# Half of the output projection's columns summed early over heads 0 to 11, and a new order of the last stretch

## The chip, the cores and the metric

The kernel runs on the 8 cores of one Trainium2 chip, all with the same program and with their own rows. The metric is the device time of the slowest core in microseconds (us), in whole executions.

## The reference

One post-layernorm block on x of shape 4 x 4096 x 2048. Attention with 16 heads of 128: q, k and v are x times three 2048 x 2048 weights, the scores are not scaled, the softmax goes over all 4096 keys, and its result is multiplied by wo. Then x1 = layernorm(x + attention). Then a router: logits x1 Wr^T + br over 8 experts, the best expert is taken with its softmax weight, and its pair of matrices (2048 to 64 to 2048) is applied, divided by 64. The result is layernorm(x1 + expert output).

## The kernel before, in words

Each core owns 2048 query rows (half of one batch entry) and computes keys and values for all 4096. The engines (PE for matmuls, DVE, ACT, POOL, and SP, which only issues DMAs) each have their own list of instructions, written out in order by loops over a common turn number `s`; semaphores tie them together. There is no planner: the order in each list is the schedule.

**Projections.** A job is one 128 x 512 (K, Q) or 512-column (V) product over 16 chunks; one chunk is a unit, four matmuls in strips of 32 output partitions (`in_strips`, L505 is the matmul, called by `project`). Head 0's jobs come first; then, during the 64 turns of head h, PE also runs the units of head h+1, spread evenly (`turn_units`). Heads 1 to 12 still carry part of the V products (288 to 336 units in 64 turns); heads 13 to 15 have K and Q alone, 192 units, run in the turns of heads 12 to 14. In the turns of head 15 there is nothing left to project. ACT moves each finished job out of PSUM (`evacuate`).

**Turns.** There are 1024 turns, 64 for each head. A turn is 32 queries in four strips against 1024 keys each: PE's scores (L545) into one of two PSUM halves, DVE's row maximum (`maximum`, L823), ACT's exponential (`exponent`, L718), then ten and eleven turns later POOL's scaling (`rescale`, L355) and DVE's transpose (`flip`, L852), and PE's product with V (`values`) up to 27 turns (`VLAG`) later. PE may start the scores of turn s once the exponential of turn s-2 is done. Finished heads go from `ost` through DRAM (`adram`, by SP) and come back as `AO`, 512 query rows at a time (`outputs`, L421).

**DMA.** Plain loads and stores are issued by SP in its order; loads that convert f32 to bf16 (all weights, and the residual x) are issued by POOL. K and Q need x again in each head: SP reloads it from `xbf` (L433), 512 KB at a time. The output weights `WO` are loaded by POOL 8 turns into head 15 (`WO_TURN`, L361), four loads of 2048 KB as written.

**Output.** For 16 tiles of 128 rows and 4 column groups there are 64 output groups `n`, each of 16 matmuls (`out_project`, L592), with two PSUM halves: group n waits until DVE has added group n-2 to the residual (`add_residual`, L862). The first `NIN` = 13 groups run between turns, six matmuls a turn from turn NSTEP-9 on, and the other 51 in the last stretch.

**The last stretch.** For j = -1 to 15, PE runs some output groups (`step_units`), turns the routed hidden values of tile j (`m_turned`, L636), turns x1 of tile j+1 (`x1_turned`, L627), runs the router and the hidden product (`hidden`, L650 and L653), and the experts' outputs in four column groups (`expert_out`, L667), two of them in each call. In a step with three groups PE's order is: group, group, `m_turned(j)`, group, `expert_out(j, 0)`, `x1_turned(j+1)`, `expert_out(j, 2)`, `hidden(j+1)`; a fourth group follows `x1_turned`. DVE's list in step j is: `route(j)` (L905 to L920), `add_residual` of two groups, variances, the third group, `norm1` of a finished tile, `add_experts(j, 0)`, `add_experts(j, 2)` (L929), `norm2(j-1)` (L884 to L898). ACT's list is: `route_exp(j)` (L774), `row_sums(j-1, 1)` (L744, L746), `m_place(j)` (L769), `root` (L751), `x1_place(j+1)` (L761), `row_sums` of the finished tile.

Of the kernel before, what the change touches and what calls it, by code (L numbers as in the profile page):

```python
# [14 lines left out]
NQ = 2048  # L15
H = 16
# [10 lines left out]
def build_nc():  # L27
# [17 lines left out]
    adram = nc.dram_tensor("adram", [H, 128, NQ], BF16)  # L45
# [28 lines left out]
    WO = big1  # L74
    AO = [big3[:, 0:8192], big2[:, 0:8192], big2[:, 8192:16384], big3[:, 0:8192]]
# [55 lines left out]
    sWO = [sem("wo%d" % g) for g in range(4)]  # L131
    sAO = [sem("ao%d" % g) for g in range(4)]
# [31 lines left out]
    jobs, job_no, job_bank, prev_user, last_job = [], {}, [], [], {}  # L164
    units = [[] for _ in range(H + 1)]
    v_group = [[] for _ in range(4)]
    for hp in range(H):
        for t in [tile_at(hp, pos) for pos in range(8)]:
            tile = [("K", hp, t, 0)] + ([("Q", hp, t, 0)] if t < 4 else []) + [("V", hp, t, i) for i in v_parts(hp, t)]
            first = len(jobs)  # L170
            for item in tile:
                p = len(jobs)
                job_no[item] = p
                jobs.append(item)
                if hp == 0:
                    job_bank.append(first_banks[p % 7])
# [6 lines left out]
            last_job[hp, t] = len(jobs) - 1  # L183
            if hp == 0:
                units[0] += [(p, 4 * r + k) for r in range(4) for p in range(first, len(jobs)) for k in range(4)]
            else:
                units[hp] += [(p, k) for p in range(first, len(jobs)) for k in range(16)]
    NJ0 = last_job[0, 7] + 1
    end_job = [last_job[hp, tile_at(hp, 7)] for hp in range(H)]
    last_kq = [max(p for p, (kind, q, t, i) in enumerate(jobs) if q == hp and kind != "V") for hp in range(H)]  # L190
# [15 lines left out]
    def turn_units(s):  # L206
        hp = s // 64 + 1
        n = len(units[hp])
        return [units[hp][u] for u in range(n) if u * 64 // n == s % 64]

    def turn_jobs(s):
        return [p for p, k in turn_units(s) if k == 15]

    OFIRST, ORATE, NIN = NSTEP - 9, 6, 13

    def out_turn(n):
        return OFIRST + (16 * n + 15) // ORATE
# [25 lines left out]
    for s in range(NSTEP):  # L243
        for p, k in turn_units(s):
            kind, hp, t, i = jobs[p]
            if p != last_job[hp, t] or k % 4 != 3:
# [3 lines left out]
    WO_TURN = NSTEP - 64 + 8  # L250
# [30 lines left out]
    with nc.Block() as block:  # L281
        @block.gpsimd
        def _(eng):
# [73 lines left out]
            def residual(i):  # L357
                eng.dma_start(TA[i % NA], xres.ap()[i, :, :]).then_inc(sRX[i % NA], 16)  # L358

            def wo(g):  # L360
                eng.dma_start(WO[:, g * 8192:(g + 1) * 8192], woch.ap()[g, :, :]).then_inc(sWO[g], 16)  # L361

            for s in range(NSTEP + PLAG):
# [4 lines left out]
                for hp, t, r in reload_after.get(s - 1, ()):  # L368
                    reload(hp, t, r)
                if s == WO_TURN:  # L370
                    eng.wait_ge(sPJ, len(jobs))
                    eng.wait_ge(sS, NSTEP - 64)
                    eng.wait_ge(sVD[0], 16 * 24)
                    eng.wait_ge(sVD[1], 16 * 24)
                    wo(0)
                    residual(0)
                    wo(1)
                    residual(1)
                    wo(2)
                    wo(3)  # L380
# [7 lines left out]
                if s >= PLAG:  # L388
                    rescale(s - PLAG)
            eng.wait_ge(sDN, NRB)  # L390
            eng.dma_start(wrtb, WrTd.ap()[:, :]).then_inc(sLdG, 16)
            eng.wait_ge(sS, NSTEP)
            residual(2)
# [13 lines left out]
        def _(eng):  # L407
# [5 lines left out]
            def store(G):  # L413
                eng.wait_ge(sO, G + 1)
                eng.dma_start(adram.ap()[G // 4, :, (G % 4) * 512:(G % 4 + 1) * 512],
                              ost[G % 2][:, :]).then_inc(sOS[G % 2], 16)

            def outputs(g):
                G = NG - 4 + g
                eng.wait_ge(sOS[G % 2], 16 * (G // 2 + 1))  # L420
                eng.dma_start(AO[g].rearrange("p (h q) -> p h q", h=16),  # L421
                              dap(adram, g * 512, [[NQ, 128], [128 * NQ, 16], [1, 512]])).then_inc(sAO[g], 16)
# [48 lines left out]
            for s in range(NSTEP):  # L471
# [10 lines left out]
                if u == 0 and 0 <= G < NG - 3:  # L482
                    store(G)
            eng.wait_ge(sAV, NG - 4)
# [17 lines left out]
        def _(eng):  # L502
# [6 lines left out]
            def project(p, k):  # L509
# [9 lines left out]
                if kind == "V":  # L519
                    if (hp, t, i) == (0, 0, 0) and k % 4 == 0:  # L520
                        eng.wait_ge(sWV0[k // 4], 16)
                    if hp and k == 0 and v_no[jobs[p]] % 32 == 0:
                        eng.wait_ge(sWV, 16 * (v_no[jobs[p]] // 32))
                x = XB[place_of(hp, t)][:, k * 512:(k + 1) * 512]
# [56 lines left out]
            def out_project(n, dc):  # L581
                i, g = n // 4, n % 4
                if dc == 0:
# [6 lines left out]
                    if n > 1:  # L590
                        eng.wait_ge(sR1, n - 1)
                mm = eng.matmul(psD[:, (n % 2) * 512:(n % 2 + 1) * 512],  # L592
                                AO[i // 4][:, dc * 512 + (i % 4) * 128:dc * 512 + (i % 4 + 1) * 128],
                                WO[:, g * 8192 + dc * 512:g * 8192 + (dc + 1) * 512],
                                start=(dc == 0), stop=(dc == 15))
# [5 lines left out]
            for s in range(NSTEP + VLAG):  # L601
# [9 lines left out]
                for q in range(ORATE * (s - OFIRST), min(ORATE * (s - OFIRST + 1), 16 * NIN)) if s >= OFIRST else ():  # L611
                    out_project(q // 16, q % 16)
# [60 lines left out]
            for j in range(-1, 16):  # L673
# [3 lines left out]
                for k, n in enumerate(ns):  # L677
                    for dc in range(16):
# [15 lines left out]
        @block.scalar  # L694
        def _(eng):
            def evacuate(p):
                kind, hp, t, i = jobs[p]
                eng.wait_ge(sPJ, p + 1)
                if kind == "V":
# [119 lines left out]
        def _(eng):  # L819
# [36 lines left out]
            def add_residual(n):  # L856
                i, g = n // 4, n % 4
                eng.wait_ge(sOP, n + 1)
                if g == 0:
                    eng.wait_ge(sRX[i % NA], 16 * (i // NA + 1))  # L860
# [181 lines left out]
```

## Time and profile before

| | us |
|---|---|
| runs shown | 2647.26 and 2964.18 (median 2805.72) |
| the profiled execution | 2650.16 |
| its span on the slowest core (core 4) | 2648.6 |
| spans of the 8 cores | 2628.4 to 2648.6 |
| busy in the span: PE, DVE, ACT, POOL | 2492.3, 2090.3, 1663.6, 1400.5 |
| granted clock of core 4 | 0.987 of full speed |

The span runs from the first to the last instruction of the slowest core; the profiled execution's own time lies 1.6 us above it. Busy time is an average over stages with different limits, so the rows below are taken stage by stage.

### The profile page before, as it was taken

Reading aid. Unit: us, or ns where it says so; the run is one execution under the profiler, and the core shown is the slowest. Engines: PE = TensorE matmul, PEld = TensorE weight load, DVE = VectorE, ACT = ScalarE, POOL = GpSimd, SP = SyncE. Lnnn points to the kernel's source line nnn. Section 1 sums busy time; section 2 is a strip of 40 time slices with the busy share of each in tenths; the row PEclk is TensorE's granted clock in tenths of the full one; section 3 lists DMA queues with packets and bytes.
Section 4 is the critical chain, followed back from the end, with each engine's and each line's share of the span. In section 5 each row is a group of like instructions: output and inputs, shape, how many; then the busy total and the mean of one; then the engine's idle time right before and its main releaser. Section 6 shows DMA issues by size and latency. Waiting matters only on the chain.

```text
span 2648.6 us, 105026 instructions; the slowest of 8 cores (2628.4 to 2648.6 us)
## 1 busy us (share of the span) xinstructions
PE 2492.3 (94%) x42048; PEld 1419.0 (54%) x42048; DVE 2090.3 (79%) x3136; ACT 1663.6 (63%) x2962; POOL 1400.5 (53%) x1885
## 2 busy tenths in 40 slices
PE   6998999999999999998999999999998967999995
PEld 4554576666556665655666666554444422344442
DVE  0018999899889999998899999999999999355554
ACT  1126666666667666666676667667676766356665
POOL 3006666666666666666566666667776776100000
PEclk9999999999999999999999999999999999999997
DMA  9978453524462435245625352444254262822211
GB/s 157 168 190 203 115 155 99 163 72 142 117 207 80 151 103 167 79 141 134 200 71 158 103 152 94 138 155 142 74 161 149 88 120 66 171 81 72 72 61 76
DMA packets 122736, 334.09 MB, mean 126 GB/s; under 512 B 10512, under 2 KB 59792, under 8 KB 115088
## 3 DMA queue, kind: packets, MB, share of 16 engines
q1 hardware_dynamic: 109440, 260.22, 29.3%
q0 software_dynamic: 12816, 67.15, 15.2%
q8 instruction: 340, 5.57, 0.9%
q14 instruction: 140, 1.15, 0.2%
HBM read 335.75 MB, written 58.72 MB: 149 GB/s over the span
## 4 chain that ended last, share of the span: by engine, by line
PE 83%; issue 6%; DVE 5%; DMA 3%; ACT 2%; POOL 1%; DVEq 0%; ACTq 0%; SPq 0%; POOLq 0%
PE psP L505 35%; PE psO L505 16%; PE psS L545 15%; PE psD L592 8%; DVE row_stats L823 3%; PE psS L505 3%; PE psE L667 2%; PE psH L653 2%; DMA big<-xbf 1%; DMA big<-wv 1%; ACT big L718 1%; DVE big L852 1%; PE psX L505 1%; PE psT L627 0%; POOL pb L355 0%
## 5 line engine op out<-in xcount | busy, mean ns | idle before, releaser
L823 DVE TENSOR_REDUCE row_stats<-psS 128x1 f32<-128x1024 f32 x1024 | 1241.5, 1212 | 342.4 <-PE psS L545 304.1
L505 PE MATMUL psP<-big 128*32 128x512 bf16 x18432 | 1224.9, 380 | 28.2 <-issue 17.4
L718 ACT ACTIVATE big<-psS,row_stats 128x1024 bf16<-128x1024 f32 x768 | 855.7, 1114 | 471.8 <-DVE row_stats L823 468.8
L355 POOL TENSOR_SCALAR big<-big,row_stats,rden 128x1024 bf16<-128x1024 bf16 x768 | 913.7, 1194 | 1.4 <-issue 1.0
L505 PEld LDWEIGHTS psP<-big 128*32 128x32 bf16 x18432 | 598.4, 100 | 341.1 <-issue 44.6
L545 PE MATMUL psS<-big 128*32 128x512 bf16 x8192 | 669.1, 381 | 64.4 <-ACT big L718 39.5
L505 PE MATMUL psO<-big 128*32 128x512 bf16 x8576 | 709.3, 392 | 6.3 <-issue 6.2
L852 DVE STREAM_TRANSPOSE big<-big 128x512 f32<-128x512 f32 x768 | 545.1, 710 | 1.4 <-POOL big L355 0.9
L545 PEld LDWEIGHTS psS<-big 128*32 128x32 bf16 x8192 | 256.1, 95 | 319.2 <-issue 187.0
L337 POOL TENSOR_TENSOR row_stats<-least,row_stats 128x4 f32<-128x4 f32 x256 | 50.9, 199 | 669.8 <-DVE least L830 669.8
L718 ACT ACTIVATE pb<-psS,row_stats 128x1024 bf16<-128x1024 f32 x256 | 285.1, 1114 | 176.0 <-DVE row_stats L823 175.4
L505 PEld LDWEIGHTS psO<-big 128*32 128x32 bf16 x8576 | 288.3, 97 | 193.2 <-issue 28.3
L355 POOL TENSOR_SCALAR pb<-pb,row_stats,rden 128x1024 bf16<-128x1024 bf16 x256 | 304.6, 1195 | 0.4 <-issue 0.4
L592 PE MATMUL psD<-big 128*128 128x512 bf16 x1024 | 232.6, 379 | 0.0
L852 DVE STREAM_TRANSPOSE big<-pb 128x512 f32<-128x512 f32 x256 | 181.5, 709 | 3.4 <-POOL pb L355 3.0
L592 PEld LDWEIGHTS psD<-big 128*128 128x128 bf16 x1024 | 96.5, 98 | 121.0 <-issue 13.0
L718 ACT ACTIVATION_READ_ACCUMULATOR big<-psS,row_stats 128x1 f32 x768 | 148.7, 194 | 0.0
L708 ACT CAST big<-psP 128x512 bf16<-128x512 f32 x184 | 106.3, 577 | 47.1 <-PE psP L505 47.1
L505 PE MATMUL psS<-big 128*32 128x512 bf16 x1664 | 103.1, 389 | 23.0 <-DMA big<-xch 17.2
L862 DVE TENSOR_TENSOR big<-psD,big 128x512 bf16<-128x512 f32 x52 | 35.6, 685 | 87.7 <-PE psD L592 87.7
L505 PEld LDWEIGHTS psX<-part,quad 128*32 128x32 f32 x2048 | 68.2, 110 | 63.6 <-issue 42.0
L358 POOL DMA_DIRECT2D big<-xres x13 | 7.1, 548 | 175.2 <-DVE big L898 112.8
(84 smaller groups left out, 1295.2 us busy)
## 6 DMA issues: line engine op xcount, KB each, us to landing
big<-xbf SPq DMA_DIRECT2D x336, 512.0 KB, 4.9
big<-xch POOLq DMA_DIRECT2D x40, 512.0 KB, 58.1
xbf<-big SPq DMA_DIRECT2D x32, 512.0 KB, 8.0
big<-vdram SPq DMA_DIRECT2D x16, 1024.0 KB, 7.3
big<-wkq POOLq DMA_DIRECT2D x15, 1024.0 KB, 11.0
vdram<-rs SPq DMA_DIRECT2D x48, 256.0 KB, 4.0
adram<-ost SPq DMA_DIRECT2D x64, 128.0 KB, 3.8
big<-woch POOLq DMA_DIRECT2D x4, 2048.0 KB, 39.1
```

The lines of the kernel that those rows point to most:

```text
L337: eng.tensor_tensor(below[:, b:b + 4], least[:, (R % 2) * 4:(R % 2) * 4 + 4], negm[:, b:b + 4], ALU.subtract).then_inc(sBE, 1)
L355: eng.tensor_scalar(p, p, fch[:, b:b + 1], rden[:, b:b + 1], ALU.mult, ALU.mult).then_inc(sRS, 1)
L505: mm = eng.matmul(out[32 * a:32 * a + 32, :], lhsT[:, 32 * a:32 * a + 32], rhs, start=start, stop=stop)
L545: mm = eng.matmul(psS[32 * a:32 * a + 32, (s % 2) * 1024 + j * 512:(s % 2) * 1024 + (j + 1) * 512], QB[h % 2][:, r * 32:(r + 1) * 32], key ...
L592: mm = eng.matmul(psD[:, (n % 2) * 512:(n % 2 + 1) * 512], AO[i // 4][:, dc * 512 + (i % 4) * 128:dc * 512 + (i % 4 + 1) * 128], WO[:, g * ...
L653: mm = eng.matmul(psH[:, :], XT[i % 2][:, mc * 128:(mc + 1) * 128], AT[:, mc * 512:(mc + 1) * 512], start=(mc == 0), stop=(mc == 15))
L667: mm = eng.matmul(psE[:, (yi % 2) * 512:(yi % 2 + 1) * 512], mT[i % 2][:, pair * 128:(pair + 1) * 128], BT[:, pair * 2048 + oc * 512:pair ...
L708: eng.copy(dst[:, t * 512:(t + 1) * 512], job_bank[p]).then_inc(sPE, 1)
L718: eng.activation(PB[R % 4][:, c * 1024:(c + 1) * 1024], psS[:, (s % 2) * 1024:(s % 2 + 1) * 1024], AF.Exp, bias=negm[:, b + c:b + c + 1], ...
L823: eng.reduce_max(negm[:, b:b + 1], psS[:, (s % 2) * 1024:(s % 2 + 1) * 1024], axis=AX.X, negate=True).then_inc(sM, 1)
L852: eng.transpose(PT[G % 2].bitcast(F32).rearrange("p (b q) -> p b q", b=16)[:, :, beta * 32:(beta + 1) * 32], PB[R % 4][:, c * 1024:(c + 1) ...
L862: eng.tensor_add(a, psD[:, (n % 2) * 512:(n % 2 + 1) * 512], a).then_inc(sR1, 1)
```

## The change

1. `adram` is laid out by tiles of 128 rows, so a store of a finished piece of a head is four runs of 256 bytes per partition instead of one of 1024, and `outputs` reads runs of 4096 bytes.
2. 32 new jobs of kind "O" of 12 units each sum the heads 0 to 11 of one tile: 16 of them for column group 3 (5, 6 and 5 in the turns of heads 12, 13 and 14) and 16 for column group 2 (turns 9 to 49 of head 15). Their left operand comes from `adram` in 128 KB pieces of four heads, loaded by SP into a ring of 4, later 8 places. ACT moves each result to `PART`, POOL adds the residual x (`XPIECE`, loaded by SP as f32) and SP stores the sum to `rdram`.
3. The groups of columns 2 and 3 then need heads 12 to 15 alone, 4 matmuls instead of 16; a tile's groups are taken in the order of columns 0, 2, 1, 3. `NIN` becomes 16 and `OFIRST` NSTEP-4. `residual` reads its second half from `rdram`, as two DMAs.
4. Three quarters of WO's group 3 are loaded at turn 768 and of group 2 at turn NSTEP-63; the rest follows in POOL's order, group 0 at NSTEP-59 and group 1 at NSTEP-51.
5. In the last stretch `x1_turned(j+1)` goes ahead of `expert_out(j, 0)` and `hidden(j+1)` ahead of `expert_out(j, 2)`. The lists of DVE and ACT stay in the order above.

```diff
+            pos = place(hp, t)
+            if pos in {13: (3, 4, 5, 6, 7), 14: (1, 2, 3, 4, 5, 6), 15: (1, 2, 3, 4, 5)}.get(hp, ()):
+                item = ("O", hp, len(o_jobs), 3)
...
+    for i in range(16):
+        p = len(jobs)
+        o_jobs.append(p)
...
+        jobs.append(("O", H, i, 2))
+        units[H] += [(p, k) for k in range(12)]
...
+        first, turns = (9, 41) if hp == H else (0, 64)
+        return [units[hp][u] for u in range(n) if first + u * turns // n == s % 64]
...
-    OFIRST, ORATE, NIN = NSTEP - 9, 6, 13
+    OFIRST, ORATE, NIN = NSTEP - 4, 6, 16
+    def columns_at(n):
+        return [0, 2, 1, 3][n % 4]
+    def heads_left(n):
+        return range(16) if columns_at(n) < 2 else range(12, 16)
...
+    for o in range(32):
+        add_turn[o_end[o] + 2] = o
+        store_turn[o_end[o] + 4] = o
+        t = 12 * 64 + 3 if o == 0 else NSTEP - 63 if o in (16, 17) else o_end[o - (1 if o < 16 else 2)] + 4
+        xpiece_turn.setdefault(t, []).append(o)
...
+            def add_input(o):
+                eng.wait_ge(sPE, o_jobs[o] + 1)
+                eng.wait_ge(sRP[o % 2], 16 * (o // 2 + 1))
+                eng.tensor_tensor(PART[o], PART[o], XPIECE[o], ALU.add).then_inc(sPL, 1)
...
+            def load_piece(m):
...
+                eng.dma_start(RING[slot(m)].rearrange("p (h q) -> p h q", h=4),
+                              adram.ap()[i, :, 4 * third:4 * third + 4, :]).then_inc(sAP[slot(m)], 16)
+            def store_partial(o):
+                _, _, i, g = jobs[o_jobs[o]]
+                eng.wait_ge(sPL, o + 1)
+                eng.dma_start(rdram.ap()[i, :, (g - 2) * 512:(g - 1) * 512], PART[o]).then_inc(sPS[o % 2], 16)
...
+                if kind == "O":
+                    o = o_jobs.index(p)
+                    m = 3 * o + k // 4
+                    if k == 0 and o in (0, 16):
+                        eng.wait_ge(sWP[i], 16)
+                    if k % 4 == 0:
+                        eng.wait_ge(sAP[slot(m)], 16 * ((m // 4 if m < 48 else (m - 48) // 8) + 1))
...
+                if kind == "O":
+                    o = o_jobs.index(p)
+                    b = o - (1 if o < 16 else 2)
+                    if b >= (0 if o < 16 else 16):
+                        eng.wait_ge(sPS[b % 2], 16 * (b // 2 + 1))
+                    eng.copy(PART[o], job_bank[p]).then_inc(sPE, 1)
...
                     if k == 2:
+                        x1_turned(j + 1)
                         if j >= 0:
                             expert_out(j, 0)
-                        x1_turned(j + 1)
...
+                if j < 15:
+                    hidden(j + 1)
                 if j >= 0:
                     expert_out(j, 2)
-                if j < 15:
-                    hidden(j + 1)
```

## Rows read from the trace of the kernel before

**Rows 1.** Stretches of heads 11, 12 and the drain: busy us (instructions) of each engine

```profile
1632.20:1761.00 128.80, 128.31 (x2504) 79.20 (x2500) 120.63 (x161) 90.04 (x169) 85.10 (x114) 1.00 0.42 129
1761.00:1881.40 120.40, 110.95 (x1988) 51.67 (x1984) 115.45 (x161) 86.88 (x163) 87.20 (x117) 1.00 0.44 140
2243.90:2292.00 48.10, 48.10 (x362) 16.17 (x360) 20.02 (x40) 12.63 (x18) 16.83 (x21) 1.00 0.62 130
```

**Rows 2.** Stretches, DVE's maximum L823 alone: DVE busy (count), clock, DMA, GB/s

```profile
1309.40:1370.30 60.90, 38.89 (x33) 1.00 0.15 46
2122.90:2222.00 99.10, 63.75 (x54) 0.95 0.63 122
2222.00:2243.90 21.90, 11.31 (x11) 1.00 0.02 8
```

**Rows 3.** DMA issues of two stretches, 1236.7 to 1254.7 and 1777 to 1793: landing

```profile
big<-xbf SPq DMA_DIRECT2D x5, 512.0 KB, 18.7
...
big<-xbf SPq DMA_DIRECT2D x6, 512.0 KB, 4.9
```

**Rows 4.** Waits from 1236.7 to 1262: total us, times, longest

```profile
DVE row_stats L823 <- PE psS L545: 9.3, 3, 7.4
```

**Rows 5.** Landings of the four woch loads (L361), then of three ost stores (L415)

```profile
DMA to landing us min/median/max: 16.6/39.1/56.1
...
DMA to landing us min/median/max: 3.5/10.2/15.5
```

**Rows 6.** POOL's operations, from the costliest groups of the page

```profile
L355 POOL TENSOR_SCALAR big<-big,row_stats,rden 128x1024 bf16<-128x1024 bf16 x768 | 913.7, 1194 | 1.4 <-issue 1.0
L337 POOL TENSOR_TENSOR row_stats<-least,row_stats 128x4 f32<-128x4 f32 x256 | 50.9, 199 | 669.8 <-DVE least L830 669.8
```

**Rows 7.** Timeline of one step of the last stretch: start us, length us

```profile
2458.69 7.07 PE L592 MATMUL psD<-big 128*128 128x512 bf16 x32
2458.96 0.17 DVE L905 TENSOR_TENSOR row_stats<-psA,brs 128x8 f32<-128x8 f32 x1 [1.25 <-PE psH L653]
2459.47 1.28 ACT L774 ACT_TABLE_LOAD   x1 [4.03 <-DVE row_stats L908]
2461.07 1.89 ACT L744 ACTIVATE big<-big 128x2048 bf16<-128x2048 bf16 x1
2463.48 0.68 DVE L862 TENSOR_TENSOR big<-psD,big 128x512 bf16<-128x512 f32 x1
2464.96 0.19 ACT L746 ACTIVATION_READ_ACCUMULATOR big<-big 128x1 f32 x1
2465.60 0.39 PE L636 MATMUL psT<-identb,big 128*128 128x128 bf16 x4
2466.13 0.58 ACT L769 COPY big<-psT 128x512 bf16<-128x512 bf16 x1 [0.98 <-PE psT L636]
2467.15 1.28 ACT L751 ACT_TABLE_LOAD   x1 [0.44 <-DVE lnw L878]
2471.00 1.06 PE L627 MATMUL psT<-identb,rs 128*128 128x128 bf16 x16
2471.76 1.93 ACT L761 COPY big<-psT 128x1024 bf16<-128x1024 bf16 x2 [3.02 <-PE psT L627]
2472.29 1.89 PE L667 MATMUL psE<-big 128*128 128x512 bf16 x8 [0.24 <-DVE big L929]
2474.02 0.55 PE L650 MATMUL psA<-quad,big 128*128 128x8 bf16 x16
2475.55 1.35 DVE L898 TENSOR_SCALAR big<-big,lnw 128x2048 f32<-128x2048 bf16 x1 [0.18 <-DVE lnw L886]
2477.87 7.07 PE L592 MATMUL psD<-big 128*128 128x512 bf16 x32
```

**Rows 8.** Stretches of the last stretch: fifteen steps, then the end, all engines

```profile
2315.40:2622.65 307.25, 294.77 (x1773) 143.85 (x1770) 158.20 (x506) 187.76 (x236) 4.75 (x9) 0.98 0.24 70
2622.65:2648.60 25.95, 6.53 (x20) 2.33 (x20) 9.75 (x32) 11.73 (x15) 0.00 (x0) 0.67 0.28 117
```

**Rows 9.** DMA issues from 2268 to 2280, the second load of AO

```profile
big<-adram SPq DMA_DIRECT2D x1, 2048.0 KB, 24.2
```

More of the change, by code:

```diff
@@ L74, in build_nc @@
     WO = big1
+    spare = [WV[:, 6144 + i * 1024:7168 + i * 1024].bitcast(F32) for i in range(2)]
+    RING = [rs[:, i * 512:(i + 1) * 512] for i in range(4)] + [KB[0][:, i * 512:(i + 1) * 512] for i in range(8)]
+    halves_q = [QB[0][:, i * 1024:(i + 1) * 1024].bitcast(F32) for i in range(2)]
+    PART = [spare[0] if o < 16 else halves_q[o % 2] for o in range(32)]
+    XPIECE = [spare[1] if o < 16 else spare[o % 2] for o in range(32)]
     AO = [big3[:, 0:8192], big2[:, 0:8192], big2[:, 8192:16384], big3[:, 0:8192]]
@@ L131, in build_nc @@
     sWO = [sem("wo%d" % g) for g in range(4)]
+    sWP = {2: sem("wp2"), 3: sem("wp3")}
+    sAP, sAF = [sem("ap%d" % i) for i in range(12)], sem("apfree")
+    sRP, sPL, sPS = [sem("rp0"), sem("rp1")], sem("partial"), [sem("ps0"), sem("ps1")]
     sAO = [sem("ao%d" % g) for g in range(4)]
@@ L186, in build_nc @@
             else:
-                units[hp] += [(p, k) for p in range(first, len(jobs)) for k in range(16)]
+                units[hp] += [(p, k) for p in range(first, len(jobs)) for k in range(last_k(p) + 1)]
+    for i in range(16):
+        p = len(jobs)
+        o_jobs.append(p)
+        job_bank.append(first_banks[4 + p % 2])
+        prev_user.append(p - 2)
+        jobs.append(("O", H, i, 2))
+        units[H] += [(p, k) for k in range(12)]
     NJ0 = last_job[0, 7] + 1
     end_job = [last_job[hp, tile_at(hp, 7)] for hp in range(H)]
-    last_kq = [max(p for p, (kind, q, t, i) in enumerate(jobs) if q == hp and kind != "V") for hp in range(H)]
+    last_kq = [max(p for p, (kind, q, t, i) in enumerate(jobs) if q == hp and kind in "KQ") for hp in range(H)]
     uses = [(hp, tile_at(hp, pos)) for hp in range(H) for pos in range(8)]
@@ L369, in _ @@
                     reload(hp, t, r)
+                if s == 12 * 64:
+                    eng.wait_ge(sPJ, job_no[v_group[3][31]] + 1)
+                    wo(3, 0, 6144, sWP[3])
                 if s == WO_TURN:
[L371 to L375, printed above, removed]
+                    eng.wait_ge(sPJ, end_job[15] + 1)
+                    wo(2, 0, 6144, sWP[2])
+                if s == WO_TURN + 4:
+                    wo(2, 6144, 8192, sWO[2])
+                    wo(0, 0, 8192, sWO[0])
+                if s == WO_TURN + 12:
+                    wo(1, 0, 8192, sWO[1])
+                if s == o_end[31] + 3:
+                    eng.wait_ge(sPL, 32)
+                    wo(3, 6144, 8192, sWO[3])
+                if s == o_end[31] + 7:
+                    for p in range(2):
+                        eng.wait_ge(sPS[p], 16 * 16)
                     residual(0)
-                    wo(1)
                     residual(1)
-                    wo(2)
-                    wo(3)
+                if s == NSTEP + 1:
+                    eng.wait_ge(sS, NSTEP)
+                    residual(2)
                 R, c = s // 4, s % 4
@@ L677, in _ @@
                 for k, n in enumerate(ns):
-                    for dc in range(16):
+                    for dc in heads_left(n):
                         out_project(n, dc)
```

117 lines of the change are left out of this document (92 added, 25 removed).

## The prediction

> **What bounds the kernel now.** I read the trace by stages, first the stretches head by head, then the steps of the last stretch. Three limits follow one another.
>
> In a turn of a head the bound is DVE or PE, depending on how many projection units lie in it. With 5 units per turn (the turns of head 11) 64 turns take 128.8 us and PE is busy for 128.3 of them; with 3 units (head 12) they take 120.4 us, PE has 9 us to spare and DVE is busy for 115.5 [rows 1]. With 4.5 units (the second half of head 8) 32 turns take 60.9 us; with none (the first 55 turns of head 15) a turn takes 99.1/55 = 1.80; in that head's last 9 turns, with 6 output matmuls each, it takes 21.9/9 = 2.43 [rows 2]. So per turn: 1.80 at none, 1.88 at 3, 1.90 at 4.5, 2.01 at 5.
>
> The drain after the last scores is PE's alone: 48.1 us, all busy [rows 1]. The last stretch is PE's too, 294.8 busy of 307.3 us for fifteen steps [rows 8], and there the timeline of one step shows how narrow the cover is: the 32 matmuls of two output groups take 6.9 us, from 2458.69 to the transposes at 2465.60. Behind them DVE's routing runs from 2458.96 to 2463.48 and ACT's sums end at 2465.15 [rows 7].
>
> **The change part by part.** The sum is made against the profiled execution, 2650.2 us. It agrees with the lower of the two runs shown (2647.3); the median of 2805.7 lies between two runs far apart and is no base for a sum.
>
> *Early jobs in heads 12 to 14.* 60, 72 and 60 units more make 252 or 264 units, 3.9 to 4.1 per turn. Between 1.88 and 1.90 per turn that is 0.02 x 192 turns = +3 us (0 if DVE alone bounds; 12 if it already goes as the straight line from 3 to 5 units, 0.065 a unit). ACT's extra copies (5 or 6 in 64 turns) fit: it is busy for 87 of 120 us. POOL's 32 additions are in no row: the nearest are 0.2 us for a sum of 128x4 and 1.19 us for 1024 columns of one bf16 operand [rows 6]; I take 1.2, as width counts there. POOL has 33 us idle in head 12, and 16 additions in 41 turns of head 15 add 0.5 us per turn to its 1.36: it stays below 1.94, so 0 us. The Trainium skill (GPSIMD Engine Reference, Elementwise — side-by-side cycle accounting, and the table of measured times) gives 4497 ns for an f32 tensor_tensor of 2048 columns on GpSimd, by which a quarter would be an estimate of 1.1 us, and the sum would not move.
>
> *WO's group 3 at turn 768.* POOL's converting loads hold up SP's. Beside a 2048 KB one at the start of head 8, five reloads of x took 18.7 us instead of 4.9 [rows 3], and DVE stood 9.3 us for want of scores [rows 4]. Here it is 1536 KB, and the reloads land about 4 us sooner while the first use comes after 8 turns as there: +2 us (0 to 8).
>
> *Head 15, rate.* 192 units in 41 turns are 4.7 per turn, 1.94 against 1.80: +6. Five of the nine slow turns go, 5 x 0.63 = -3. Together +3.
>
> *Head 15, DMA.* This is the term I am least sure of. POOL issues 1536 KB at turn 961, 2560 KB at 965 and 2048 KB at 973. A 2048 KB load lands in 16.6 us and four with two residuals in 56 [rows 5], so 15 us for each: the first part is done 11 us after issue, at 14 to 16 us into the head (PE asks for it at turn 969, 16 us), the second by about 33, the third 15 us after turn 973. SP meanwhile has 8 pieces and 2 x-pieces to bring before turn 969, and then per job three pieces, one x-piece and one store, 128 rows each. Two such stores beside the WO loads took 10.2 and 15.5 us, 3.5 once they were over [rows 5]. If they queue so, hardly a piece lands before the converting loads pause at 33 us: PE, and with it all engines, stands from turn 969 on, some 16 us. Then turn 973 starts the next load; the ring's 8 pieces carry PE on, but ACT's copy of the third job waits for the store of the first, which ACT's order puts ahead of the exponentials: 8 us more. Sum +24. Below: 0 if small DMAs pass between the large ones and the ring's lead is enough; above: 55, when each job's five DMAs go one by one at 10 us until all 6144 KB are in. The range is wide because no row has so many of SP's DMAs beside a converting load.
>
> *Drain.* 208 matmuls less 54 ahead of the last scores were 154 in the drain; now 160 less 24 are 136: 18 x 0.23 (48.1/208 with the values' 54 units) = -4. The AO rows for group 16 are now wanted at the drain's end, 15 us sooner; that load took 24.2 us from 2268.7 on [rows 9], so 2292.9 against a need at about 2288 to 2292: +2 (0 to 5).
>
> *Step -1.* Four full groups become two of 16 and two of 4 matmuls: 24 x 0.216 (6.91/32) = -5.
>
> *Fifteen steps.* Here 312 matmuls are gone (47 full groups before; 22 full, 22 short now), 67 us of PE. How much is left depends on the routing. Count from the end of `hidden(j)` on PE. `expert_out(j-1, 2)` now comes next, but DVE's list has `add_experts(j-1, 2)` and `norm2(j-2)` before `route(j)`. From the start of those 8 matmuls at 2472.29 to the end of L898 at 2476.90 is 4.6 us [rows 7]. So routing starts at +4.6 instead of +0.3, and its 4.5 us (2458.96 to 2463.48) end at 9.1. PE has only 1.73 for the experts plus 20 matmuls, 4.3, until 6.0: it waits 3 us for `m_turned`. The third group waits for the first one's addition, behind the routing: it starts at 9.8. ACT: exponential at 4.6 + 2.1 = 6.7 (2458.96 to 2461.07), sums 4.1 until 10.8, `m_place` until 11.4, root until 13.1, `x1_place` 1.9. In a full-short-full step the third group ends at 13.3, x1's halves are turned at 14.2, placed at 16.0, and the hidden product of 3.85 (2474.02 to 2477.87) ends at 20.0. In a short-full-short step ACT's chain is the bound: placed at 15.0, end 19.0. With a fourth, short group 20.7. Before: 19.2 with three groups. In steps 12 and 13 x1 waits for a norm of the same step: 22.4 and 21.3; step 14, without groups, 19.9; step 0 and 1 lack the experts or norm2 ahead: 15.5 and 17.0. Sum: 15.5 + 17.0 + 4 x 20.0 + 4 x 19.0 + 2 x 20.7 + 22.4 + 21.3 + 19.9 = 293.5 against 307.3 [rows 8]: -14 (0 to -25, for errors of about 0.8 us a step).
>
> *The end* was 26 us from the last hidden product [rows 8]; the routing of tile 15 comes 4.3 later: +4.
>
> Tile 7's residual, issued after `norm2(0)`, is wanted some 8 us after; it may cost 1 us once.
>
> **Sum:** 3 + 2 + 3 + 24 - 4 + 2 - 5 - 14 + 4 = +15, so 2665 us. Both halves of the change give away what PE saves: the matmuls are taken out of a stretch where the routing then sets the pace, and put where transfers collide.
>
> **The rivals.** *A, the forecast:* loads collide and the routing binds, 2665, with its own range of 2645 to 2695. *B, the pieces come in time:* the term of 24 is near 0, 2641. For it: SP's DMAs have eight places of lead, about 13 us; against: rows 3 and 5. *C, slower by over 2%:* the place is turn 969 to the end of WO's loads; each job's five DMAs at 10 us or more, so nothing moves until the 45 us of converting loads are over, and ACT's wait for stores adds its own 10. Price 55 to 65 instead of 24, 2696 to 2706 and above with the upper ends in heads 12 to 14. It decides when more than about 60 us of standing time show in head 15. The Trainium skill (DMA: Bandwidth & Descriptors, Queues, rings and completion order, on arbitration) says that each DMA engine goes round its queue rows one packet at a time; by that rule each of the 8 rows that an engine has of a piece waits for a large packet, and the sum would be that of this rival. *D, faster by over 2%:* the reordering covers the routing as its order on PE suggests, PE's 67 us come off the steps instead of 14, the end costs nothing, and the loads do not collide: 2650 + 3 + 2 + 3 - 4 + 0 - 5 - 67 = 2582; with the collision 2606 to 2608, within 2%. Against it: DVE's list, which the change leaves alone. *E:* POOL falls behind with its additions, if one takes over 1.6 us (then 1.36 + 0.4 x 1.6 passes 1.94): at twice 1.19, 0.3 x 41 turns = 12 us, 2677.
>
> **How the numbers follow.** A 0.45, B 0.22, C 0.14, D 0.08 over 2% and 0.04 with the collision, E 0.07. 2% is 53 us, about what a measurement of this kernel can tell from no change. Faster 0.07, same 0.80, slower 0.13, as some of C and D stay within. The range leaves out D and the worst of C: 2622 (B with the low ends of the steps and of heads 12 to 14) to 2702.
>
> **What would show it.** *Right:* in head 15 PE stands at the first strips from the ring with a DMA `big<-adram` as releaser, and ACT's copy of a job waits for a store to rdram; pieces land in 10 us and more while woch loads run; heads 12 to 14 take 120 to 123 us. In the last stretch PE's L636 waits for DVE's L920 in each step, about 3 us, L905 starts over 4 us after the last L653, and the steps are 19 to 21 us long. *Wrong:* steps of 14 to 17 us, PE busy throughout (D); head 15 below 130 us (B) or above 180 (C); POOL without idle time in head 15 (E).

## The result and the profile after

The changed kernel takes 2698.9 us (median of 11 runs, 2695.8 to 2721.8). Against the kernel before on the same chip the ratio is 1.0189, with a 95% interval of 1.0149 to 1.0229: slower by 1.9%, clear of noise; whether by more than 2% stays open, as the interval holds 2%. (The median of 2667.8 shown for the kernel before holds disturbed runs that the ratio leaves out.) The predicted 2665 us lie 34 us below; the range of 2622 to 2702 holds the time, but the forecast was no measurable change, and there is one, and the forecast's own range (rival A, 2645 to 2695) ends 4 us short of it.

The page after: the busy line, and the shares of the chain that ended last.

```profile
PE 2489.9 (92%) x43200; PEld 1480.4 (55%) x43200; DVE 2099.7 (78%) x3136; ACT 1679.3 (62%) x2994; POOL 1449.9 (54%) x1935
...
PE 79%; DMA 7%; issue 6%; DVE 4%; ACT 2%; POOL 1%; DVEq 0%; SPq 0%; ACTq 0%; POOLq 0%
```

PE is busy as long as before. The 384 output matmuls that the short groups leave out (32 groups of 12) came back as the 1536 shorter ones of the early jobs, hence 43200 for 42048, and where the clock is low a matmul is busy for longer. DMA, 3% of the chain before, is now 7%.

The stretches after, slowest core: length, busy us of PE, weight loads, DVE, ACT and POOL, then granted clock, DMA share, GB/s. They are heads 12, 13, 14 and 15, then from the last scores to the first hidden product, the fifteen steps, the end.

```profile
1756.10:1884.50 128.40, 119.75 (x2228) 65.72 (x2224) 116.90 (x161) 88.66 (x166) 90.37 (x119) 0.99 0.62 173
1884.50:2009.00 124.50, 119.00 (x2278) 68.91 (x2280) 117.57 (x162) 90.30 (x169) 95.64 (x123) 1.00 0.60 175
2009.00:2136.20 127.20, 118.44 (x2232) 65.87 (x2228) 116.91 (x161) 88.47 (x165) 91.00 (x119) 0.99 0.49 150
2136.20:2286.00 149.80, 120.75 (x1979) 62.39 (x1972) 117.38 (x159) 86.40 (x160) 105.62 (x133) 0.90 0.77 172
2286.00:2355.00 69.00, 62.88 (x475) 22.83 (x474) 29.59 (x64) 26.98 (x35) 21.49 (x29) 1.00 0.76 149
2355.00:2665.35 310.35, 246.13 (x1453) 117.78 (x1452) 151.38 (x491) 181.96 (x231) 9.59 (x18) 0.91 0.27 70
2665.35:2695.70 30.35, 8.85 (x28) 3.16 (x26) 12.68 (x37) 11.74 (x15) 0.00 (x0) 0.67 0.26 105
```

Read against the slowest core before: head 12 is 128.4 us instead of 120.4 [rows 1], head 15 149.8 instead of 121.0, the steps 310.4 instead of 307.3 with 49 us less of PE in them (246.1 for 294.8), the end 30.4 instead of 26.0 [rows 8]. The sum of the prediction and what came of it, in us:

| stretch | predicted | measured |
|---|---|---|
| turns before head 12 | 0 | -4.9 |
| heads 12 to 14 | +5 | +18.2 |
| head 15 | +27 | +28.8 |
| last scores to first hidden product | -7 | -2.6 |
| fifteen steps | -14 | +3.2 |
| end | +4 | +4.4 |
| sum | +15 | +47.1 |

Head 15 after. First the waits on DMAs (us in total, times, longest). Then the DMAs from 2156 to 2169 us, while woch loads run: packets, MB and share of the engines' time of POOL's and of SP's queue, and the issues (count, size, median us to landing).

```profile
PE psP L628 <- DMA big<-adram: 8.3, 2, 5.2
...
ACT big L842 <- DMA rdram<-big: 8.0, 1, 8.0
...
PE psP L628 <- DMA big<-woch: 1.5, 1, 1.5
```

```profile
q0 software_dynamic: 154, 2.16, 98.5%
q1 hardware_dynamic: 98, 0.10, 2.7%
...
big<-woch POOLq DMA_DIRECT2D x1, 2048.0 KB, 18.7
big<-adram SPq DMA_DIRECT2D x6, 128.0 KB, 21.8
rdram<-big SPq DMA_DIRECT2D x1, 256.0 KB, 18.3
```

Each wait that was forecast is there: PE for WO, PE for pieces, ACT for a store, with a landing of 17 to 24 us for SP's small DMAs. It came later than forecast: the first eight pieces are issued at 2132 us, before POOL's load, and land in 4 to 9 us, so the stand at turn 969 is only 1.5 us and the rest follows when the ring is used up.

The step after, by its timeline (start us, length us): routing, PE's wait for it, and the next full group. The last two lines are the third group of step 0 and the experts in step 8, both behind a wait.

```profile
2432.63 1.67 PE L805 MATMUL psE<-big 128*128 128x512 bf16 x7
2434.14 4.48 PE L730 MATMUL psD<-big 128*128 128x512 bf16 x20
2436.93 0.16 DVE L1049 TENSOR_TENSOR row_stats<-psA,brs 128x8 f32<-128x8 f32 x1
2441.83 0.38 PE L774 MATMUL psT<-identb,big 128*128 128x128 bf16 x4 [3.21 <-DVE big L1064]
2442.27 3.61 PE L730 MATMUL psD<-big 128*128 128x512 bf16 x16
...
2362.13 5.16 PE L730 MATMUL psD<-big 128*128 128x512 bf16 x16 [1.81 <-DVE big L1006]
...
2527.15 2.87 PE L805 MATMUL psE<-big 128*128 128x512 bf16 x8
```

The routing starts 4.3 us after the hidden product ends and the experts' matmuls start, and PE waits 3.2 us for it. In this step the 16 matmuls behind the wait take 3.6 us. In others they do not: 5.2 us at 2362 and 5.0 at 2605, the experts' eight 2.9 at 2527 instead of 1.9 [rows 7]. The granted clock of the steps is 0.91 of full speed against 0.98 before [rows 8]: PE stood, and what follows runs for a while at the lower of its two levels.

### The profile page after: what moved, and what is told of

Read it like the earlier page. It is cut to its first block, busy times and chain, and to the rows that moved or that the text cites. A ratio compares the mean times of both kernels' runs of the same rounds, so it can differ in the third digit from the quotient of the medians.

```text
span 2695.7 us, 108076 instructions; the slowest of 8 cores (2670.4 to 2695.7 us)
## 1 busy us (share of the span) xinstructions
PE 2489.9 (92%) x43200; PEld 1480.4 (55%) x43200; DVE 2099.7 (78%) x3136; ACT 1679.3 (62%) x2994; POOL 1449.9 (54%) x1935
## 4 chain that ended last, share of the span: by engine, by line
PE 79%; DMA 7%; issue 6%; DVE 4%; ACT 2%; POOL 1%; DVEq 0%; SPq 0%; ACTq 0%; POOLq 0%
PE psP L628 37%; PE psO L628 17%; PE psS L682 14%; PE psD L730 3%; PE psS L628 3%; PE psE L805 2%; PE psH L791 2%; DMA big<-adram 1%; DMA vdram<-rs 1%; DVE row_stats L967 1%; DMA big<-wv 1%; PE psX L628 1%; DMA big<-xbf 1%; DMA big<-rdram 1%; DVE big L1064 1%
## 5 line engine op out<-in xcount | busy, mean ns | idle before, releaser
L967 DVE TENSOR_REDUCE row_stats<-psS 128x1 f32<-128x1024 f32 x1024 | 1244.9, 1216 | 370.9 <-PE psS L682 331.3
L628 PE MATMUL psP<-big 128*32 128x512 bf16 x19200 | 1263.1, 381 | 40.0 <-DMA big<-xbf 16.9
L628 PEld LDWEIGHTS psP<-big 128*32 128x32 bf16 x19200 | 634.6, 100 | 356.1 <-issue 56.1
L682 PEld LDWEIGHTS psS<-big 128*32 128x32 bf16 x8192 | 272.3, 95 | 248.8 <-issue 99.4
L628 PEld LDWEIGHTS psO<-big 128*32 128x32 bf16 x8576 | 295.6, 98 | 182.8 <-issue 23.5
L730 PE MATMUL psD<-big 128*128 128x512 bf16 x640 | 160.7, 402 | 8.4 <-DVE big L1006 5.2
L628 PE MATMUL psS<-big 128*32 128x512 bf16 x1664 | 101.0, 387 | 20.6 <-DMA big<-xch 15.3
L730 PEld LDWEIGHTS psD<-big 128*128 128x128 bf16 x640 | 61.5, 102 | 95.5 <-issue 36.1
L1073 DVE SCALAR_TENSOR_TENSOR big<-psE,big 128x512 bf16<-128x512 f32 x52 | 35.7, 691 | 76.4 <-PE psE L805 76.1
## 6 DMA issues: line engine op xcount, KB each, us to landing
adram<-ost SPq DMA_DIRECT2D x64, 128.0 KB, 4.2
```

Of the source, the lines that this page charges most:

```text
L628: mm = eng.matmul(out[32 * a:32 * a + 32, :], lhsT[:, 32 * a:32 * a + 32], rhs, start=start, stop=stop)
L682: mm = eng.matmul(psS[32 * a:32 * a + 32, (s % 2) * 1024 + j * 512:(s % 2) * 1024 + (j + 1) * 512], QB[h % 2][:, r * 32:(r + 1) * 32], key ...
L730: mm = eng.matmul(psD[:, (n % 2) * 512:(n % 2 + 1) * 512], AO[i // 4][:, (i % 4) * 2048 + dc * 128:(i % 4) * 2048 + (dc + 1) * 128], WO[:, ...
L967: eng.reduce_max(negm[:, b:b + 1], psS[:, (s % 2) * 1024:(s % 2 + 1) * 1024], axis=AX.X, negate=True).then_inc(sM, 1)
L1073: eng.scalar_tensor_tensor(a, psE[:, (yi % 2) * 512:(yi % 2 + 1) * 512], 1.0 / 64.0, a, ALU.mult, ALU.add).then_inc(sX2, 1)
```

## The experiments

Stage times below are medians over the cores of the profiled run (those with all their records, six or more), worked out as above from the starts of DVE's maxima and the ends of the hidden products. The six kernels with the same code up to the last scores (changed, e1, e2, e7, e8, e9) show the scatter: 377.8 to 379.9 us for heads 12 to 14 together, 146.4 to 147.8 for head 15, up to 2.3 for a single head. e4 has no ratio on record.

| kernel | heads 12, 13, 14 | head 15 | steps | end | time against before (95%) |
|---|---|---|---|---|---|
| before | 119.4, 119.4, 121.3 | 120.6 | 306.7 | 25.7 | 1 |
| changed | 128.2, 126.0, 124.8 | 147.6 | 307.6 | 28.8 | 1.0189 (1.0149 to 1.0229) |
| e1 | 128.8, 124.2, 125.2 | 147.0 | 260.4 | 25.0 | 1.0027 (0.9994 to 1.0059) |
| e2 | 128.0, 123.8, 126.0 | 147.0 | 295.1 | 29.8 | 1.0134 (1.0112 to 1.0156) |
| e3 | 118.8, 118.8, 121.0 | 120.7 | 331.3 | 30.0 | 1.0104 (1.0084 to 1.0123) |
| e4 | 124.0, 125.6, 124.6 | 129.6 | 260.0 | 25.0 | |
| e5 | 128.2, 124.4, 124.1 | 139.9 | 260.6 | 25.4 | 0.9992 (0.9980 to 1.0005) |
| e6 | 121.5, 123.8, 123.1 | 129.8 | 260.3 | 25.3 | 0.9889 (0.9867 to 0.9910) |
| e7 | 129.6, 123.7, 124.7 | 146.4 | 263.8 | 25.3 | 1.0041 (1.0001 to 1.0081) |
| e8 | 129.4, 124.5, 125.4 | 147.1 | 301.3 | 29.0 | 1.0183 (1.0143 to 1.0222) |
| e9 | 128.6, 125.8, 125.5 | 147.8 | 341.2 | 30.0 | 1.0355 (1.0337 to 1.0374) |
| e10 | 129.2, 125.4, 126.6 | 140.9 | 260.1 | 25.0 | 0.9982 (0.9972 to 0.9993) |

**The order of the last stretch.** e1 undoes point 5:

```diff
                     if k == 2:
-                        x1_turned(j + 1)
                         if j >= 0:
                             expert_out(j, 0)
+                        x1_turned(j + 1)
...
-                if j < 15:
-                    hidden(j + 1)
                 if j >= 0:
                     expert_out(j, 2)
+                if j < 15:
+                    hidden(j + 1)
```

> The changed kernel with point 5 undone: in the last stretch PE's order is that of the kernel before, all else as changed. Theory T (the routing on DVE, held behind add_experts and norm2, and the clock that falls while PE waits, set the pace of the steps): the wait of L774 for L1064 (3.2 us a step) goes to under 0.5, steps of three groups take 15.5 to 17.5 us instead of 19 to 22.5, fifteen steps about 255 us instead of 310, the end 26 instead of 30, sum about -58: 2640 us. Rival S (short groups with two PSUM halves, or ACT's sums, set the pace whatever PE's order): the steps stay at 19 us and more, 2680 to 2700 us. Head 15 stays at about 150 us by both.

The steps of e1, slowest core, columns as above:

```profile
2357.00:2617.20 260.20, 230.16 (x1428) 111.93 (x1455) 154.09 (x496) 182.43 (x231) 9.53 (x18) 0.97 0.34 82
```

47 us go from the steps and 4 from the end, and the clock is back at 0.97. The order of PE's list takes away all that the 312 missing matmuls give; the short groups by themselves do not hold the steps at 19 us (theory T, and rival S is out). 2648.8 us instead of the 2640 expected, in the main as the steps take 260, not 255. e7 and e9 each undo one half.

e7 (only `hidden` moved back):

```diff
-                if j < 15:
-                    hidden(j + 1)
                 if j >= 0:
                     expert_out(j, 2)
+                if j < 15:
+                    hidden(j + 1)
```

> The changed kernel with half of point 5 undone: hidden(j+1) goes back behind expert_out(j, 2), x1_turned(j+1) stays ahead of expert_out(j, 0). If the harm comes from the second half of the experts behind hidden (theory T: it holds up the routing), the fifteen steps take 258 to 266 us as in e1 (260), with up to 2 us more in each of steps 12 and 13, where x1 waits for a norm of the same step and now holds up the experts as well: 2650 us. Rival X (the turning of x1 ahead of the experts does the harm): 285 to 308 us in the steps, 2675 to 2695 us.

e9 (only `x1_turned` moved back):

```diff
                     if k == 2:
-                        x1_turned(j + 1)
                         if j >= 0:
                             expert_out(j, 0)
+                        x1_turned(j + 1)
```

> The other half of point 5 alone on the changed kernel: hidden(j+1) ahead of expert_out(j, 2), and x1_turned(j+1) back behind expert_out(j, 0). With e1 (neither, 260 us for the fifteen steps), e7 (x1 first, 264) and the changed kernel (both, 308) it makes the four. Theory T (the second half of the experts behind hidden holds up DVE's routing): 300 to 315 us, with 3 us waits of L774 for L1064, the end 29 to 30, 2685 to 2700 us. Rival Y (only both together do it): below 285.

The steps of e7, then those of e9, slowest cores:

```profile
2361.50:2627.70 266.20, 236.34 (x1460) 113.53 (x1458) 155.02 (x496) 181.82 (x231) 9.52 (x18) 0.96 0.34 81
```

```profile
2363.00:2712.10 349.10, 271.03 (x1453) 123.18 (x1452) 150.35 (x491) 182.40 (x231) 9.60 (x18) 0.85 0.23 62
```

So of the four: neither 260, x1 first 264, both 308, hidden first alone 341 us. The harm is the hidden product ahead of the experts' second half. x1 first costs 3 us alone, and saves 34 where the hidden product is early: it was the half that limits the damage. e9 was expected at 300 to 315 and missed. PE's timeline in e9 shows what was left out, the placing of x1 by ACT (L905), which nothing covers once the hidden product comes right behind the turning:

```profile
2482.74 0.38 PE L774 MATMUL psT<-identb,big 128*128 128x128 bf16 x4 [3.15 <-DVE big L1064]
2483.23 5.24 PE L730 MATMUL psD<-big 128*128 128x512 bf16 x16
...
2492.97 0.54 PE L788 MATMUL psA<-quad,big 128*128 128x8 bf16 x16 [1.88 <-ACT big L905]
2493.37 5.29 PE L791 MATMUL psH<-big 128*128 128x512 bf16 x16
```

Two waits in a step, and behind each one matmuls at the lower clock: 5.2 us where 3.6 are normal, and a granted clock of 0.85 over the stretch.

e2 leaves PE's order as changed and turns DVE's list instead:

```diff
-                if j >= 0:
-                    route(j)
...
+                if j == 13:
+                    variance(15, 0)
+                if j < 15:
+                    route(j + 1)
                 if j >= 0:
                     add_experts(j, 2)
                 if j >= 1:
                     norm2(j - 1)
```

> The changed kernel with PE's order as changed, and in DVE's list route(j+1) moved ahead of add_experts(j, 2) and norm2(j-1) (in step 13 with variance(15, 0) ahead of it). Theory T: routing starts 0.3 us after the hidden product instead of 4.3, PE does not wait for m_turned, then ACT's chain (exponential, sums that now start after the addition of the experts at +6, m_place, root, x1_place) is next at 18 to 18.5 us a step: fifteen steps about 277 us, sum about -35 with the end: 2663 us. Rival S: steps stay at 19 to 22 us. Rival U (the order on PE is bad by itself, not through DVE's list): no gain either.

It gives 12 us instead of 31. PE's wait for the routing is gone (0.6 us in the steps of e2, 40.2 in the changed kernel), and another stands in its place, that of the third group for the addition of the first, which is now behind `add_experts` and `norm2` (waits over the steps of e2: us in total, times, longest):

```profile
PE psD L730 <- DVE big L1006: 24.7, 11, 2.9
```

DVE's list has three things to do first, and whichever is last holds PE, which has a cover of 28 matmuls only. So the wait for the routing hangs on DVE's order, and the size expected is denied: 35 us more than in e1 stay with PE's new order.

e3 is the kernel before with point 5 alone, the same lines as in e1 the other way round.

> The kernel before with point 5 of the change alone. Theory T: with three full groups PE has 8.6 us of cover after the hidden product, the routing ends at 9.1 to 9.3, so PE waits 0.5 us for m_turned and ACT's sums delay m_place: steps 19.9 to 20.3 instead of 19.2 (22.9 instead of 22.2), fifteen steps +10 to +14, the end +4: 2662 to 2668 us beside 2648 for the kernel before. Rival U (the new order itself is better or neutral, the short groups alone do the harm): 2640 to 2650 us.

Steps +24.6 us, not +10 to +14. Up to step 9 they are 20.1 and 23.2 us, about as worked out (+6 us for these ten), but from step 10 on 22.5 to 27.5 (+19 for five). There tile j+1's x1 waits for a norm of the same step, and now the experts stand behind it. The timeline of a late step:

```profile
2558.99 1.23 PE L627 MATMUL psT<-identb,big 128*128 128x128 bf16 x16 [2.46 <-DVE big L892]
2560.01 3.44 PE L667 MATMUL psE<-big 128*128 128x512 bf16 x8
2563.28 3.62 PE L592 MATMUL psD<-big 128*128 128x512 bf16 x15
```

2.5 us of waiting, then the experts at half speed (3.4 for 1.9). So the new order is worse even with full groups.

**The clock.** e8 is the changed kernel, with needless transposes where PE waits for the routing:

```diff
+            def keep_busy(j, count):
+                n = flip_no[("m", j, 0)]
+                eng.wait_ge(sTXS, n - 1)
+                for q in range(count):
+                    eng.transpose(psT[:, (n % 2) * 1024:(n % 2) * 1024 + 128], XT[j % 2][:, 0:128], identb[:, :])
...
                     if k == 1 and j >= 0:
+                        if j >= 1:
+                            keep_busy(j, 50)
                         m_turned(j)
```

> The changed kernel, with 50 transposes of a 128x128 tile that nobody needs run by PE in each step from 1 to 13 between the second output group and m_turned(j), where it waits 3.2 us for the routing (they take 0.055 us each at the full clock, 2.8 us). Theory K (part of the steps' length is the clock, which falls while PE waits: a third group of 16 matmuls then took 4.9 to 5.2 us instead of 3.6, the experts' 8 took 2.9 to 3.6 instead of 1.9): the granted clock stays at full speed there and the fifteen steps take 295 to 300 us instead of 307.6 (median of the cores). Rival L (the waits alone make the length): 307 us or more, as work is added.

The steps of e8, slowest core:

```profile
2362.10:2662.70 300.60, 270.09 (x2104) 151.13 (x2102) 150.76 (x491) 181.99 (x231) 9.49 (x18) 0.96 0.27 72
```

650 added matmuls make the stretch 6 us shorter (301.3 for 307.6; 10 on the slowest cores): the clock goes from 0.91 to 0.96. Theory K has the sign right, and 301.3 lies just outside its 295 to 300. Of the 10 us between the slowest cores 3.3 are step 0, which got no transposes. In single steps, steps 2, 7 and 9 of the slowest core go from 22.7, 21.6 and 21.9 to 20.0, 20.1 and 20.6, which are the 20.0, 20.0 and 20.7 of the prediction. Steps 12 to 14 gain nothing; they have a wait more, which the transposes do not fill. In time against the kernel before, 1.0183 for 1.0189, nothing can be told: 6 us are 0.2%.

**The loads.** e4 is e1 with three of the converting loads cut to 64 columns, so most of the weights of these groups are left out. Group 2 (1536 and 512 KB) and the last 512 KB of group 3 still come in head 15. The three lines:

```diff
-                    wo(3, 0, 6144, sWP[3])
+                    wo(3, 0, 64, sWP[3])
...
-                    wo(0, 0, 8192, sWO[0])
+                    wo(0, 0, 64, sWO[0])
...
-                    wo(1, 0, 8192, sWO[1])
+                    wo(1, 0, 64, sWO[1])
```

> As e1_old_order, but WO's group 0 and 1 and the first part of group 3 are loaded with 64 columns only (so the outputs of these groups and sums use wrong weights): what is left of the converting loads in head 15 is 1536 KB at its start and 512 KB at turn 965, and none at the start of head 12. Theory T (the loads collide): head 15 falls from 150 to 126 to 130 us, the three heads before it from 380 to about 370, of that head 12 from 128 to 123. Rival V (the jobs themselves, ACT's copies, POOL's additions and PE's 4.7 units a turn cost it): head 15 stays over 140, head 12 at 128.

e6 goes on from there and leaves out most of SP's loads for the new jobs; their stores stay whole:

```diff
-                eng.dma_start(RING[slot(m)].rearrange("p (h q) -> p h q", h=4),
-                              adram.ap()[i, :, 4 * third:4 * third + 4, :]).then_inc(sAP[slot(m)], 16)
+                eng.dma_start(RING[slot(m)][0:16, 0:128],
+                              adram.ap()[i, 0:16, 4 * third, :]).then_inc(sAP[slot(m)], 16)
...
-                eng.dma_start(XPIECE[o], xres.ap()[i, :, g * 512:(g + 1) * 512]).then_inc(sRP[o % 2], 16)
+                eng.dma_start(XPIECE[o][0:16, 0:64], xres.ap()[i, 0:16, g * 512:g * 512 + 64]).then_inc(sRP[o % 2], 16)
```

> As e4_tiny_loads, and each of SP's loads for the new jobs (pieces and x-pieces) moves 16 rows of 256 bytes instead of 128 rows of 1024 or 2048 (so the early sums are wrong). In e4 heads 13 and 14 stayed at 124 to 126 us, 4 to 6 above the kernel before, and head 15 at 129.6. Theory P (what is left is PE's units: 4 a turn instead of 3, 4.7 in head 15): heads 13 and 14 stay within 1 us of e4, head 15 at 126 to 130. Rival Q (what is left is SP's traffic beside the reloads of x): heads 13 and 14 fall to 120 to 122, head 15 to 124.

Heads 12, 13 and 15 in e6, slowest core:

```profile
1759.90:1882.50 122.60, 117.27 (x2228) 63.88 (x2224) 117.14 (x161) 88.52 (x166) 90.31 (x119) 1.00 0.45 139
1882.50:2006.30 123.80, 118.92 (x2280) 68.94 (x2283) 117.97 (x162) 90.25 (x169) 95.64 (x123) 1.00 0.45 142
2129.10:2258.90 129.80, 113.05 (x1979) 58.21 (x1972) 117.50 (x159) 86.24 (x160) 105.62 (x133) 0.96 0.35 94
```

Head 15 splits in two: 120.6 before, 129.8 with the jobs, few of SP's bytes and what is left of WO, 129.6 with SP's bytes, 147.0 with WO's groups 0 and 1 as well. So 9 us come with the jobs and 17 with the collision; in this head SP's bytes cost nothing until these loads run beside them. In heads 12 to 14, 360.1 us become 368.4 with the jobs alone (+8.3), 374.2 with SP's bytes (+5.8), 378.2 with group 3's load (+4.0), each to about 2 us. In both parts theory P or T has most of it; e4 missed its 370 for the three heads by 4, and e6 its condition of staying within 1 us in heads 13 and 14 (1.8 and 1.5 less), a share that is Q's.

What the 9 us are, theory P (PE's units) has only in part. In e6, on all eight cores, the same six turns of head 15 (20, 28, 40, 48, 53 and 57) take 2.5 to 3.5 us, and in each DVE's transpose waits for POOL's scaling, 4.7 us in the six; the other 37 of turns 9 to 49 take 1.93. Turn 53, where POOL first adds a residual and then issues a DMA:

```profile
2232.96 1.28 POOL L431 TENSOR_TENSOR big<-big 128x512 f32<-128x512 f32 x1
2234.78 0.60 POOL L426 DMA_DIRECT2D big<-woch  x1 [0.54 <-POOL big L431]
2236.97 0.71 DVE L996 STREAM_TRANSPOSE big<-big 128x512 f32<-128x512 f32 x1 [1.63 <-POOL big L419]
2237.60 1.19 DVE L967 TENSOR_REDUCE row_stats<-psS 128x1 f32<-128x1024 f32 x1
```

Against 1.93, and 1.80 once the jobs are over, the six are 7 us too long. The changed kernel has the same six. No kernel without POOL's additions was run, so their share is read from the trace alone.

e5 and e10 keep all bytes and spread them (group 3 too, in three and in six parts):

```diff
-                if s == WO_TURN + 4:
-                    wo(2, 6144, 8192, sWO[2])
-                    wo(0, 0, 8192, sWO[0])
-                if s == WO_TURN + 12:
-                    wo(1, 0, 8192, sWO[1])
+                if s >= WO_TURN + 12 and (s - WO_TURN - 12) % 4 == 0 and (s - WO_TURN - 12) // 4 < 9:
+                    c = (s - WO_TURN - 12) // 4
+                    if c < 4:
+                        wo(0, c * 2048, (c + 1) * 2048, sWO[0])
...
```

> As e1_old_order, but the converting loads are issued in parts of 2048 columns: group 3's first three at turns 768, 772, 776; groups 0, 2 (rest) and 1 in nine parts, one every 4 turns from turn 973 on. The same bytes, spread. Theory T (loads in a row hold up SP's DMAs): a part takes 4 us of the engines in each 8, SP's DMAs wait for one part and not for a row of them; head 15 falls from 147 (median of the cores) to 128 to 138 us, head 12 from 128 to 125: 2628 to 2638 us beside 2649 for e1. Rival V (the jobs themselves): no change. Rival W (the bytes bind, spread or not): head 15 over 143.

> As e5_spread_loads, but parts of 1024 columns: group 3's first six at turns 768 to 778, groups 0, 2 (rest) and 1 in 18 parts, one every 2 turns from turn 969 on. Theory T: each part is 2 us of the engines, so a DMA of SP waits less for any; head 15 goes from 139.9 (e5, median of the cores) to 132 to 137 us, head 12 to 125 to 127: 2636 to 2642 us, 0.3 to 0.5% under the kernel before. Rival W (the share of the engines counts, not the length of a part): head 15 at 139 to 142.

DMA issues of e5 from 2160 to 2200 us:

```profile
big<-adram SPq DMA_DIRECT2D x19, 128.0 KB, 7.7
big<-woch POOLq DMA_DIRECT2D x4, 512.0 KB, 10.2
rdram<-big SPq DMA_DIRECT2D x5, 256.0 KB, 6.4
```

The pieces land in 7.7 us instead of 21.8, and head 15 falls by 7 us (147.0 to 139.9), less than the 9 to 19 expected. Parts half as long change nothing (140.9), which fits rival W: what counts, once the loads are apart, is their share of the engines. The gain is one of the medians: on the core that ends last, head 15 still takes 147.7 us in e5 and 148.6 in e10, for 147.1 in e1. Head 12 does not gain in either, where both expected 1 to 4 us. e10 ends at 0.9982 of the kernel before, an interval just under 1; its time is 2644 us and e5's 2645. That is the best version found, and no gain one would ship the 32 jobs, the ring and the second `adram` for.

## Why the prediction was right or wrong

**What failed.** The forecast was +15 us, no change that can be told, and the two profiled executions are 47 apart. Of the 32 us between, 17 lie in the fifteen steps, 13 in heads 12 to 14, 4 between the last scores and the first hidden product and 2 in head 15; the turns before head 12 differ by -5 between the two slowest cores. The step with the largest share is that matmuls behind a wait were priced at the full clock.

**Head 15, +27 against +28.8, by two errors that cancel: luck.** The collision and its three waits were forecast rightly. It was priced at 24 and is 17 to 18 (147.6 less 129.8), with PE in part at its lower clock (0.90 over this head). The term of the rate was taken as +3 and is +9. 1.94 us for a turn of 4.7 units was right, 1.93 in e6, but POOL's additions had been put at 0 because its mean load stays below a turn; six turns in which DVE waits for POOL are 7 us too long.

**Heads 12 to 14, +5 against +18.2 (18.9 in the medians): two terms too small and one missing.** The 4 units a turn were priced at 0.02 us, between 3 and 4.5 units, where DVE was thought to bound; they cost 8.3/192 = 0.04 (0.02 x 192 is also 3.8, where the sum has 3). The term for WO's group 3 had the right place and the right comparison [rows 3, 4] and a measured 4.0 for its 2, within its bounds. Missing altogether was SP's traffic in these heads, 5.8 us by e4 and e6: the pieces and stores had been priced in head 15 only.

**The fifteen steps, -14 against +3.2.** The chain was right: PE's wait of 3.2 us (40.2 us in 14 steps, 3 each predicted) and steps of 18.7, 20.6, 20.1 and 19.2 us for 19.0, 20.7, 20.0 and 19.0 worked out. The step that failed is that every matmul behind a wait was still priced at 0.216 us. Where the clock had fallen, the third group took 5 us and the step 0.8 to 2.7 more; e8 gives 6 us of that back in the medians. The other large part are steps 12 to 14: 24.1, 23.3 and 22.8 us in the medians for 22.4, 21.3 and 19.9 worked out, 7 us, and e8 gives none of it back. There PE also waits for the norm behind x1 (2.4 us in each of steps 12 and 13, 9.3 in step 14), and in steps 13 and 14, and in e8's step 12, the lower clock follows that wait. Step 14:

```profile
2653.55 1.86 PE L765 MATMUL psT<-identb,rs 128*128 128x128 bf16 x16 [9.32 <-DVE rs L1036]
2657.43 3.57 PE L805 MATMUL psE<-big 128*128 128x512 bf16 x8 [0.98 <-ACT big L913]
```

1.86 for 1.06 and 3.57 for 1.89 [rows 7] are 2.5 of the 2.9 us. Step 0 of the slowest core, and of no other (19.1 against 15.9 us), also lost 3.6 us in which DVE waited for `rdram`'s half of a residual (1.6 us) and PE behind it, at the lower clock; that load is new and no term had it.

**Last scores to the first hidden product, -7 against -2.6.** 42 matmuls of 0.216 us fewer are 9 us. PE, which did not stand here before, now stands 6: 3.0 in the drain, where behind a short group it waits twice for an addition by DVE, 1.2 for the AO rows (landed in 24.8 us, as in the row [rows 9]), 0.3 for one more addition, and 1.3 for placing x1, which the short last group no longer covers. Only the AO wait had a term.

**The rest.** The end was right (+4; +4.4 on the slowest cores, +3.1 in the medians). POOL's addition is 1283 ns for 128x512, against 1.2 taken:

```profile
L431 POOL TENSOR_TENSOR big<-big 128x512 f32<-128x512 f32 x32 | 41.1, 1283 | 0.0
```

The estimate of 1.1 us, a quarter of the Trainium skill's figure for 2048 columns (GPSIMD Engine Reference, Elementwise — side-by-side cycle accounting), is 14% below this row; the sum does not hang on it.

**The rivals.** D is out, by steps of 17 to 24 us; the reason given, DVE's list, is borne out in part, as turning it gave 12 of 47 us (e2). B is out by head 15. C was not needed: head 15 at 149.8 lies between its 180 and B's 130. E is out as priced, since an addition takes 1.28 us and not over 1.6, but its mechanism is there in single turns. The forecast A had the signs of all stages right but one. What put the kernel past the threshold of a measurable loss was the sum of terms of one sign, some too small and some missing: the 4 units a turn (8 for 3), SP's traffic beside them (6), the lower clock (6 by e8, as much again by the trace) and PE's waits before the first hidden product (5 without a term). The wide range holds the time; the chance of 0.80 for within 2% is borne out only as far as 1.9% with an interval up to 2.3% can, and the statement that 2% is about what can be told from no change is not: the interval is 0.4% to either side.

By the Trainium skill's rule of arbitration (DMA: Bandwidth & Descriptors, Queues, rings and completion order) each DMA engine goes round its queues a packet at a time. The trace agrees in kind: while both queues had work, from 2156 to 2169 us, POOL's moved 154 packets and SP's 98, but 2.16 MB against 0.10, and seven of the eight DMAs that SP issued in these 12 us landed only after the large load beside them (2182.1). Applied as in rival C, 10 us for each of five DMAs in a row, it gave too much: all eight had landed by 2187, together.

## What to carry to other kernels

Moving an instruction earlier in one engine's list gives nothing if the reader's list keeps its order: here the hidden product went ahead of 1.7 us of PE's work, and its routing began 4.3 us after it instead of 0.3. Taking matmuls out of a stretch also takes out the cover of every chain beside it, so work the chains out again with the new cover before choosing an order, and price what follows a wait of PE at the lower clock too. When work moves to a stretch with idle engines, look at the DMA queues of that stretch first; 17 of the 27 us lost in head 15 were transfers that met. And an engine whose mean load is below the turn can still be late in single turns, when an added operation and a DMA issue fall together.

## What the runs showed that was not expected

Needless work can shorten a stretch: 650 added transposes in PE's waits made it 6 us shorter, the granted clock 0.96 instead of 0.91 (e8). And two changes of order can be far from additive: +3 us (e7), +81 (e9), +47 together.
